# A one-layer language tower: embedding rows added to position rows by the gathering transfer

**Profiler page.** The page is one execution under the profiler, slowest core; times in us unless marked ns, Lnnn a source line. Parts: engine busy times, 40 slices in busy tenths (PEclk is TensorE's granted clock), DMA queues, the critical chain, the costliest instruction groups (busy, mean ns, idle before and its releaser), DMA issues. The chain is left out here.

```text
span 1060.2 us, 29328 instructions
## 1 busy us (share of the span) xinstructions
PE 879.1 (83%) x9548; PEld 636.6 (60%) x9549; DVE 717.5 (68%) x2258; ACT 556.3 (52%) x1097; POOL 561.5 (53%) x629
## 2 busy tenths in 40 slices
PE   1988817999989899999986019999999999998884
PEld 0444402566555555665553018898898989986673
DVE  7787547888887888888863148864554545456663
ACT  2555402677767667777775127643433434345562
POOL 7454111555666566666675522566565656643332
PEclk9999956999999999999998559999999999999998
DMA  6788531222334333333211056953232232345661
GB/s 211 249 279 257 196 95 32 68 79 76 77 67 82 83 75 74 77 73 73 61 35 36 12 161 197 253 134 52 46 50 49 45 54 45 52 115 169 191 200 20
DMA packets 110876, 111.25 MB, mean 105 GB/s; under 512 B 23850, under 2 KB 102954, under 8 KB 108685
## 3 DMA queue, kind: packets, MB, share of 16 engines
q1 hardware_dynamic: 93342, 86.22, 28.1%
q0 software_dynamic: 17408, 23.41, 11.8%
HBM read 58.40 MB, written 35.59 MB: 89 GB/s over the span
## 5 line engine op out<-in xcount | busy, mean ns | idle before, releaser
L942 DVE CUSTOM_DVE_ANT_0 junk<-psum,masks 128x384 bf16<-128x384 f32 (+1 forms) x512 | 259.9, 538 | 64.0 <-PE psum L1104 47.5
L904 ACT ACTIVATE probs<-psum 128x768 f32<-128x768 f32 (+1 forms) x256 | 200.7, 785 | 128.4 <-PE psum L1122 126.0
L1418 POOL DMA_INDIRECT out<-y,dst_row x71 | 135.9, 1914 | 183.3 <-DVE y L1618 105.4
L1104 PE MATMUL psum<-ks,qz 112*128 112x384 f16 (+2 forms) x576 | 170.8, 316 | 40.4 <-DMA ks<-valid_row 21.6
L1728 PE MATMUL psum<-w,h 128*128 x1704 | 193.1, 273 | 4.2 <-issue 4.0
L1728 PEld LDWEIGHTS psum<-w,h 128*128 128x128 f16 x1704 | 164.1, 98 | 25.1 <-issue 6.3
L1457 ACT ACTIVATE gel<-psum,b_col 128x256 f32<-128x256 f32 x224 | 92.3, 473 | 148.5 <-PE psum L1714 148.5
L1714 PE MATMUL psum<-xT_e,w 128*128 128x256 f16 x1344 | 153.7, 275 | 3.0 <-issue 1.6
L1714 PEld LDWEIGHTS psum<-xT_e,w 128*128 x1344 | 132.5, 99 | 19.8 <-issue 3.4
L832 POOL TENSOR_SCALAR_AFFINE_SELECT probs<-probs 128x512 f32<-128x512 f32 x120 | 76.7, 639 | 127.0 <-ACT probs L904 126.6
L1122 PE MATMUL psum<-qz,ks 113*128 113x256 f16 x736 | 123.4, 274 | 0.0
(11 more groups left out here) (184 smaller groups left out, 1272.4 us busy)
## 6 DMA issues: line engine op xcount, KB each, us to landing
w_here<-w SPq DMA_DIRECT2D x15, 1024.0 KB, 4.8
w_here<-w SPq DMA_DIRECT2D x24, 512.0 KB, 5.5
v_rows<-v_t SPq DMA_DIRECT2D x8, 544.0 KB, 5.2
vs<-v_rows SPq DMA_DIRECT2D x16, 272.0 KB, 4.9
pe_xs<-pe_tab SPq DMA_DIRECT2D x32, 128.0 KB, 5.5
h_rows<-h_t SPq DMA_DIRECT2D x32, 128.0 KB, 4.7
w_in<-w SPq DMA_DIRECT2D x8, 512.0 KB, 5.7
q_stack<-qk SPq DMA_DIRECT2D x32, 128.0 KB
```

What stands on the lines that cost most here:

```text
L904: a_.activation(probs[:, p % 4, 0:n, :, :].rearrange("p j a t -> p (j a t)"), flat_pt(p)[:, 0:n * TWO], ACT.Exp, scale=SCALE).then_inc(s_e ...
L942: v_.tensor_tensor_reduce(out=junk[:, s % 2, 0:width], in0=psum[:, s % 2, 0:width], in1=masks[:, at:at + width], scale=1.0, scalar=-3.0e38 ...
L1104: last = nc.tensor.matmul(psum[:, s % 2, to * P:(to + n) * P], qz[0:ONES_ROW, p, a, query_at(t):query_at(t) + P], ks[0:ONES_ROW, p, src:sr ...
L1418: nc.gpsimd.indirect_dma_start(k.out, bass.IndirectOffsetOnAxis(dst_row[:, u, h:h + 1], 0), y[:, u % 2, h, :], None, compute_op=ALU.add).t ...
```

**Old kernel.**

| | us |
|---|---|
| median of 3 runs | 1064.05 (1063.02 to 1064.24) |
| the profiled execution | 1062.02 |
| its span | 1060.2 |
| PE busy in the span | 879.1 (83%) |
| DVE busy | 717.5 (68%) |
| POOL busy | 561.5 (53%) |
| ACT busy | 556.3 (52%) |
| PE busy in 60 to 80 us | 17.47 of 20.00 |
| POOL busy in 60 to 80 us | 7.91 of 20.00 |

**Reference program.**

```python
emb = emb_table[x]                      # x: 2 x 2048 token numbers, rows of 256 float32
h = emb + pe[None, :, :]                # pe: sine and cosine table, one row per position
h = h + attn(layernorm(h))              # 16 heads, windows of 128, one projection out
h = h + moe(layernorm(h))               # 8 experts of 256 x 1024 x 256, best 2 per token

def layernorm(x, eps=1e-5):
    return (x - mean(x)) / sqrt(var(x) + eps)
```

**Change tried.** Position rows are loaded by SyncE into `h_t`, and the gather of POOL adds embedding rows to what lies there (`compute_op=ALU.add`). The sum on VectorE and its semaphore are gone. A position load waits until the former rows of its buffer are stored and normalised; a gather waits for its position load; the store of `h_t` and the statistics wait for the gather. `pe_xs` holds the normalised rows alone.

```diff
@@ SyncE
 def load_positions(i, r):
     for u in range(GROUP):
-        wait(sp, s_hi, (i * 2 + r - 2) * GROUP + u + 1)
-        wait(sp, s_lo, (i * 2 + r - 2) * GROUP + u + 1)
-        sp.dma_start(pe_xs[:, r, u, :], pe_tab[bass.ds(((i * 2 + r) * GROUP + u) * P, P), :]).then_inc(s_pe[r][u], 16)
+        wait(sp, s_h_out[r][u], i * 16)
+        wait(sp, s_xs, (i * 2 + r - 2) * GROUP + u + 1)
+        sp.dma_start(h_t[:, r, u, :], pe_tab[bass.ds(((i * 2 + r) * GROUP + u) * P, P), :]).then_inc(s_pe[r][u], 16)
 def store_h(i, r):
     for u in range(GROUP):
         t = (i * 2 + r) * GROUP + u
-        sp.wait_ge(s_h, t + 1)
+        sp.wait_ge(s_emb[r][u], (i + 1) * 16)
         sp.dma_start(h1_rows[bass.ds(t * P, P), :], h_t[:, r, u, :]).then_inc(s_h_out[r][u], 16)
@@ GpSimd
 def gather(i, r, u):
     t = (i * 2 + r) * GROUP + u
-    held(pool, s_passed, (s_h_out[r][u], i * 16), (s_xs, t + 1 - 2 * GROUP))
-    g_.indirect_dma_start(h_t[:, r, u, :], None, emb, bass.IndirectOffsetOnAxis(idx_all[:, t:t + 1], 0))\
+    held(pool, s_passed, (s_pe[r][u], (i + 1) * 16))
+    g_.indirect_dma_start(h_t[:, r, u, :], None, emb, bass.IndirectOffsetOnAxis(idx_all[:, t:t + 1], 0), compute_op=ALU.add)\
       .then_inc(s_emb[r][u], 16)
@@ VectorE, statistics
         dve.wait_ge(s_emb[r][u], (i + 1) * 16)
-        dve.wait_ge(s_pe[r][u], (i + 1) * 16)
-        v_.tensor_tensor(h_t[:, r, u, :], h_t[:, r, u, :], pe_xs[:, r, u, :], ALU.add).then_inc(s_h, 1)
-        dve.wait_ge(s_h, t + 1)
         wait(dve, s_xs, t + 1 - GROUP)
         v_.bn_stats(stat[:, u, :], h_t[:, r, u, :]).then_inc(s_stat, 1)
```

More of the change, by code:

```diff
@@ L157, in build @@
             s_pe = [[sem(f"position_loaded{r}{u}") for u in range(GROUP)] for r in two]
-            s_h = sem("h_added")
             s_h_out = [[sem(f"h_stored{r}{u}") for u in range(GROUP)] for r in two]
```

**After the run.** Slower: a run takes 5.7% more time than it did.

The changed kernel takes 1122.85 us (median of 4, 1121.48 to 1124.76) against 1063.53 us for the kernel before: 59 us more, a ratio of 1.0568 (95% interval 1.0535 to 1.0602).

A forecast was written before the change was run, and what follows sets the result against it. TensorE was taken as nearly the bound of the first stage, with the programs' order setting the rest of a turn. 1064 + 39 (turns) + 8 (adding) + 4 (start) = 1115; predicted 1116 us, range 1097 to 1145.

The forecast's parts named there:

- The main cause: POOL, each turn: gathers wait for position loads issued at 68.67; last inverse deviation moves to about 81.3 from 73.7.
- What VectorE saved: VectorE, each turn: four sums of 0.42 us go, ahead of the inverse deviations; no gain entered the forecast's sum.
- From load to first gather: Start of a turn: position loads land 5.5 us after issue by the median, moving the first gather to about 74.
- What adding costs on POOL: POOL's gathers: 0.6 us more each if adding costs that, 2.5 per turn, 15 in all; about half taken, 8.
- The rest of a turn: From last inverse deviation to next position loads: order unchanged, 7.4 us (73.71 to 81.14).
- the lower clock: TensorE: if longer pauses lower its granted clock, some 20 us more, outside the sum.
- The start: First gathers of the stage: they too wait for positions, about 4 us.
- A turn was forecast at 20.0 us: First stage: 5.5 + 7.0 + 0.1 + 7.4, 6.5 more than 13.5; six turns make 39 us.
- The strongest case for the other side: First stage: loads land before POOL needs them, VectorE's 1.7 us per turn closes TensorE's wait: 1057 us; faster 0.02.

**Why the prediction of a slower kernel was right, and where its terms were off.**

**The main cause.** The change makes each gather wait for its position rows, and SyncE issues the loads of those only at the end of a turn, behind the value store. POOL runs its program in order and has an inverse deviation of the next group behind each gather, so VectorE's normalised rows and TensorE's transposes wait for transfers of a group that is needed one turn later. The kernel before with that wait alone added, plain gathers and the sum still on VectorE, took 1109.33 us, 48 us over 1061.37; the whole change makes it 59 us slower. With the wait in place, issuing the loads earlier brings the changed kernel to 1077.77 us, and putting the inverse deviations ahead of the gathers to 1081.43 us. The Trainium skill, page "PSUM — Partial Sum Buffer", section "Engine vs sequencer instructions", says that GpSimd's queue is strictly first in, first out; the trace agrees: the operands of a group's four inverse deviations were ready at 98.0 us, and the first was computed from 104.17 us, behind the gather of 103.13 us.

**What VectorE saved was worth nothing that could be measured.** The prediction put it at nothing once the gathers wait. VectorE was busy 9.6 us less, and yet its wait for inverse deviations rose to 70.5 us, from 6.4. The changed kernel without any adding, and the kernel with the wait and VectorE's sum, took the same time, 1108.64 and 1109.33 us, each ratio known to half a per cent.

**From load to first gather: 5.5 us predicted, 3.95 measured.** The landing time was read from the kernel before, whose DMA engines were busy 0.81 to 0.90 of the time from 40 to 100 us. With turns nearly twice as long the share fell to 0.50 to 0.59 from 40 to 160 us, and the median landing to 3.1 us. Apart from the first loads of the stage, the traces show what it goes with: how closely SyncE's load of expert weights, 512 KB, is issued ahead. In the kernel before it ends 0.6 to 0.7 us ahead of the position loads, and their medians are 5.7 to 6.9 us in four turns; in the one turn without a weight load, from 94.75, it is 4.6 us. In the changed kernel 2.2 us or more lie between them, and the medians are 3.1 to 3.2 us. The changed kernel with spare matmuls has turns of both kinds: the first gather came 6.2 to 7.2 us after the issue where that distance was 0.6 to 0.7 us, and 3.9 us where it was 4.0 us or no weight load was issued. No run moved the weight load alone, so that it is the cause isn't shown by experiment.

**What adding costs on POOL: right, but only half was counted.** The prediction took 0.6 us more for an adding gather, 2.5 us per turn, from the gap between the adding and the fetching transfers of the expert stage (1.91 and 1.28 us), and then halved it. The adding ones there scatter rows into DRAM, those here gather into SBUF, so that the gap would carry over was a guess that came true. Measured: 1.59 against 1.00 us of a gather, 2.38 against 1.78 us for a pair, 2.4 us per turn. Taking the adding out of the changed kernel gave 12.5 us back by the ratios.

**The rest of a turn: 7.4 us predicted, 10.74 measured.** This is the term that missed most. It was carried over from the kernel before as unchanged order. The order is unchanged, but TensorE ran it at the lower clock: transposes and values took 8.66 us (113.41 to 122.07) at 0.50, against 5.13 us (74.60 to 79.73) before, where the stage ran at 1.00. The prediction named the lower clock as a case beside the sum, worth some 20 us, and left it out of its likeliest case; 3.3 us in each of six turns is 20 us. But this term and the landing above hang together, and 20 us is not what a full clock would give back: with spare matmuls in TensorE's idle time, the way from transposes to value store was 8.5 us shorter over five turns, that from loads to first gather 7.7 us longer, as the loads then followed the weight load more closely, and the kernel took 1124.25 us. TensorE's timeline in the kernel before, start of transposes and of the next queries:

```profile
74.60 1.31 PE L439 MATMUL psum<-ident,x 128*128 128x128 f16 x16 [1.44 <-DVE x L399]
...
79.73 0.38 PE L450 MATMUL psum<-ones_g,all_bias 3*128 3x512 bf16 x1
```

and in the changed one:

```profile
113.41 1.87 PE L435 MATMUL psum<-ident,x 128*128 128x128 f16 x16 [7.28 <-DVE x L395]
...
122.07 0.60 PE L446 MATMUL psum<-ones_g,all_bias 3*128 3x512 bf16 x1
```

The Trainium skill, page "TensorE: Matmul & The Clock Gate", section "HAM oscillation — how this bites in real kernels", describes a kernel whose waits between bursts of matmuls leave each next burst cold. The trace agrees: 7.3 us of standing still, then 0.50 through the next 9.4 us. The changed kernel with spare matmuls put into TensorE's idle time shows both levels: 8.65 us for transposes and values at 0.50 after 6.6 us of idle time, 5.14 us at 1.00 after 1.5 us.

**The start: 4 us predicted, 0.4 measured.** The first gathers do begin later (4.9 us against 3.5), but TensorE's first transposes waited 22.0 us instead of 21.6, since in both kernels VectorE had biases to split until some 12 us, and from 17.4 or 17.7 us the weights, ahead of the first normalised rows. The delay was counted without asking what else the first transposes wait for.

**The sum.** A turn was forecast at 20.0 us, with the halved adding 21.3; it took 3.95 + 9.39 + 10.74 = 24.1 us. The parts that were too small, clock and adding, come to 4.3 us a turn, 26 us in six; too long a landing (1.55 us a turn) and a delay at the start that wasn't there (3.6 us) offset 13 us of it, and the first turn grew by 9.0 us in place of the 10.9 us of the later ones. That 1116 us lies only 7 us below the measured 1122.85 is in good part the luck of errors that cancel.

**The strongest case for the other side** was that the loads would land before POOL needs them and the kernel would reach 1057 us. The first gather starts 3.95 us after they are issued; what makes POOL wait is that they are issued late. Even with them issued 8.5 to 11.6 us ahead of the value store the kernel took 1077.77 us, 1.0153 times the kernel before (1.0124 to 1.0182), so no order tried here made the adding gather pay. Early loads and inverse deviations ahead of the gathers were not run together.

**What stays open.** What a full clock would be worth with landings unchanged is not measured: the spare matmuls kept it at 1.00 in some turns only, and moved the landings. That the weight load in front is what delays them rests on the traces alone. With the loads issued early 17 us are left, 9.1 of them in the first turn, whose loads were not moved; what the adding gather itself costs there isn't separated from this.

**What to carry to other kernels.**

A sum folded into a transfer makes two independent transfers a chain, load before gather; the question is not what the sum cost on its engine but when the first transfer can be issued, and what stands behind the second one in the issuing engine's program. Where a wait is added to an engine that runs in order, follow the instructions behind it, not the transfer itself: here the gathered rows were needed a turn later, and the loss came from a 0.6 us instruction queued behind them. If such a wait opens pauses on TensorE like those here, of 7 us, price the work after each pause at the lower clock; but before counting that as recoverable, ask what faster work would issue sooner, and behind which transfer it would then queue. A landing time read from one order of issues isn't kept in another.

**What was not expected of the hardware.**

- With no pause between its matmuls TensorE stayed at 0.50 for 9.4 us (busy 9.38 of 9.39 us, window 113.40 to 122.79). In this turn the clock rose only within the queries and keys that follow: in the turn before, their stretch from 98.71 to 106.00 had a mean of 0.87. With the spare matmuls it rose within the values in some turns: from 66.98 a group of six took 1.46 us, the next, from 68.58, took 0.83 us.
- Behind an adding gather POOL's inverse deviation shows 1.17 us instead of 0.58, and it starts before the gather's span ends (104.17 against 103.13 + 1.59). The two spans overlap, and only the distance from pair to pair, 2.38 against 1.78 us, is a safe measure.
- Each adding gather shows 96 packets more: the software queue of the page moved 20480 packets in place of 17408, with the same 23.41 MB, for 32 gathers. With the adding alone taken out it is 17408 again.
